# Three dense and five gathered memory heads instead of four and four, with three row slots, three table slots and masks in quarters

### What does this kernel compute?

```python
def _pk(x, Wq_pk, pk_keys):                       # 8 heads, 64 keys a side, 4096 slots a head
    q = (x @ Wq_pk).reshape(b, n, P, HEADS, DIM_KEY).transpose(2, 0, 1, 3, 4)
    sim = jnp.einsum('pbnhd,pkhd->pbnhk', q, pk_keys)
    scores, idx = jax.lax.top_k(sim, PK_TOPK)
    index = (idx[0][..., :, None] + (idx[1] * NUM_KEYS)[..., None, :]).reshape(b, n, HEADS, 256)
    score = (scores[0][..., :, None] + scores[1][..., None, :]).reshape(b, n, HEADS, 256)
    final_scores, pk_idx = jax.lax.top_k(score, 16)
    return jax.nn.softmax(final_scores, axis=-1), jnp.take_along_axis(index, pk_idx, axis=-1)
# ffn: every token and head gets its own key and value row, then causal attention over them
k = jnp.einsum('bnhk,bnhkd->bnhd', kv_scores, keys_table[ind])      # 16 rows of 64
v = jnp.einsum('bnhk,bnhkd->bnhd', kv_scores, values_table[ind])
sim = jnp.where(causal, jnp.einsum('bihd,bjhd->bhij', q, k), neg)
out = jnp.einsum('bhij,bjhd->bhid', jax.nn.softmax(sim, axis=-1), v)
```

### What was edited?

The split of the heads becomes three dense and five gathered. Row slots are numbered through over tiles (`q = SPARSE * i + g`), with three of them; table slots also go through, with three instead of four; the mask of a dense head is made in four pieces of 16 x 64 instead of two of 32 x 64. The map from chosen candidates to row numbers handles all five gathered heads at once. The sizes of the three-part scores shrink from 512 to 384, and the durations that `plan` works with are changed to suit.

```diff
-DENSE = 4
+DENSE = 3
 SPARSE = HEADS - DENSE
-RING = 2
+RING = 3
 KEPT = 3
-STREAM = 4
+STREAM = 3
...
-HALVES = 2
+HALVES = 4
...
-GROUPS = 4
-TOP_STAGES, MAP_STAGES = 2 * HEADS // GROUPS, 3 * SPARSE // GROUPS
+TOPS = 4
+TOP_STAGES = 2 * HEADS // TOPS
...
-    + SPARSE // GROUPS * [ops(dve=2.2), ops(dve=1.9), ops(dve=3.8)] + [ops(dve=0.7, act=0.5), ops(dve=0.8)]
+    + [ops(dve=2.8), ops(dve=2.4), ops(dve=4.5)] + [ops(dve=0.7, act=0.5), ops(dve=0.8)]
...
-        ops(pe=0.95, act_=0.75), ops(pe=0.95) if n % (CHUNKS // HALVES) else ops(pe=0.95, dve_=1.4))] \
+        ops(pe=0.95, act_=0.75), ops(pe=0.95) if n % (CHUNKS // HALVES) else ops(pe=0.95, dve_=0.8))] \
...
                     for c in range(CHUNKS):
-                        r = c % STREAM
+                        r = (g * CHUNKS + c) % STREAM
...
                     for g in range(SPARSE):
-                        if g % GROUPS == 0:
+                        if g == 0:
                             pool.wait_ge(rows_chosen, 1)
                             pool.sem_inc(rows_chosen, -1)
-                        pool.wait_ge(slot_free[g % RING], 1)
-                        pool.sem_inc(slot_free[g % RING], -1)
+                        q = SPARSE * i + g
+                        pool.wait_ge(slot_free[q % RING], 1)
+                        pool.sem_inc(slot_free[q % RING], -1)
                         for r in range(TOPK):
                             pool.indirect_dma_start(
-                                out=rows[:, g % RING, r, :], out_offset=None, in_=kv_table,
+                                out=rows[:, q % RING, r, :], out_offset=None, in_=kv_table,
...
-                copy(part[:, 0, :], lifted[:], part_high)
+                copy(part[:, 0, :], lifted[:, 0:DENSE * P], part_high)
...
-                for k in range(SPARSE // GROUPS):
-                    group = slice(k * GROUPS, (k + 1) * GROUPS)
-                    step(V.tensor_copy(fin_t[:], fin_p[:, group, :].rearrange("p g r -> p r g")))
-                    hot4 = hot.rearrange("p c (r g) -> p c r g", g=GROUPS)
...
+                step(V.tensor_copy(fin_t[:], fin_p[:].rearrange("p g r -> p r g")))
+                hot4 = hot.rearrange("p c (r g) -> p c r g", g=SPARSE)
...
-                    slot = rows[:, g % RING, :, :]
+                    q = SPARSE * i + g
+                    slot = rows[:, q % RING, :, :]
...
-                    dve.sem_inc(slot_free[g % RING], 1)
+                    dve.sem_inc(slot_free[q % RING], 1)
```

More of the change, by code:

```diff
@@ L295, in build @@
         causal = sb("causal", [P, P], BF16)
-        places = sb("places", [P, CAND, GROUPS], U16)
+        places = sb("places", [P, CAND, SPARSE], U16)
         head_off = sb("head_off", [P, HEADS])
@@ L345, in build @@
         fin_p = sb("fin_p", [P, SPARSE, TOPK], U16)
-        fin_t = sb("fin_t", [P, TOPK, GROUPS], U16)
-        work = sb("work", [P, TOPK * DENSE * KEYS], U16)
-        hot = work[:, 0:CAND * TOPK * GROUPS].rearrange("p (c k) -> p c k", c=CAND)
+        fin_t = sb("fin_t", [P, TOPK, SPARSE], U16)
+        work = sb("work", [P, CAND * TOPK * SPARSE], U16)
+        hot = work[:, 0:CAND * TOPK * SPARSE].rearrange("p (c k) -> p c k", c=CAND)
         sims2 = work[:].bitcast(F32)[:, 0:2 * HEADS * KEYS].rearrange("p (g k) -> p g k", k=KEYS)
@@ L353, in build @@
             "p (g c) -> p g c", c=CAND)
-        row_f = sb("row_f", [P, TOPK * GROUPS])
+        row_f = sb("row_f", [P, TOPK * SPARSE])
         w_sum = sb("w_sum", [P, HEADS])
         w_inv = sb("w_inv", [P, KEPT, HEADS])
-        row_i = sb("row_i", [P, KEPT, SPARSE // GROUPS, TOPK, GROUPS], U32)
+        row_i = sb("row_i", [P, KEPT, TOPK, SPARSE], U32)
         row_w = sb("row_w", [P, KEPT, HEADS, TOPK])
@@ L368, in build @@
         above = sb("above", [P, KEPT, DENSE, 2, KEYS])
-        part = sb("part", [P, 3, BANK], BF16)
+        part = sb("part", [P, 3, DENSE * P], BF16)
         closed = sb("closed", [P, 2, KEYS // HALVES, KEYS], BF16)
         weight = sb("weight", [P, 2, BANK])
-        left = weight[:, 1, :]
+        left = weight[:, 1, 0:DENSE * P]
         table = sb("table", [P, STREAM, BANK])
@@ L615, in _ @@
                     for g in range(SPARSE):
-                        if g % GROUPS == 0:
+                        if g == 0:
                             pool.wait_ge(rows_chosen, 1)
                             pool.sem_inc(rows_chosen, -1)
-                        pool.wait_ge(slot_free[g % RING], 1)
-                        pool.sem_inc(slot_free[g % RING], -1)
+                        q = SPARSE * i + g
+                        pool.wait_ge(slot_free[q % RING], 1)
+                        pool.sem_inc(slot_free[q % RING], -1)
                         for r in range(TOPK):
                             pool.indirect_dma_start(
-                                out=rows[:, g % RING, r, :], out_offset=None, in_=kv_table,
+                                out=rows[:, q % RING, r, :], out_offset=None, in_=kv_table,
                                 in_offset=bass.IndirectOffsetOnAxis(
-                                    ap=row_i[:, i % KEPT, g // GROUPS, r, g % GROUPS:g % GROUPS + 1], axis=0),
-                            ).then_inc(rows_landed[g % RING], 16)
+                                    ap=row_i[:, i % KEPT, r, g:g + 1], axis=0),
+                            ).then_inc(rows_landed[q % RING], 16)
         @block.tensor
@@ L1004, in gather @@
                 for g in range(SPARSE):
-                    use = (SPARSE // RING) * i + g // RING + 1
-                    act.wait_ge(rows_landed[g % RING], b * (PER_USE * (SPARSE // RING) * NT) + PER_USE * use)
+                    q = SPARSE * i + g
+                    act.wait_ge(rows_landed[q % RING], b * (PER_USE * (SPARSE * NT // RING)) + PER_USE * (q // RING + 1))
                     act.sem_inc(rows_seen, 1)
@@ L1011, in gather @@
                     for r in range(TOPK):
-                        row = rows[:, g % RING, r, :]
+                        row = rows[:, q % RING, r, :]
                         last = nc.scalar.activation(row, row, ACT.Copy, scale=row_w[:, i % KEPT, g, r:r + 1])
@@ L1252, in by_key @@
             def by_key(w, fold):
-                both = work[:].rearrange("p (r k) -> p r k", k=DENSE * KEYS)
+                both = work[:, 0:TOPK * DENSE * KEYS].rearrange("p (r k) -> p r k", k=DENSE * KEYS)
                 flat = [P, TOPK * DENSE, KEYS // 2, 2]
-                step(V.tensor_tensor(work[:].rearrange("p (r k t) -> p r k t", k=KEYS // 2, t=2),
+                step(V.tensor_tensor(work[:, 0:TOPK * DENSE * KEYS].rearrange("p (r k t) -> p r k t", k=KEYS // 2, t=2),
                                      code[:, w, :, :, :].rearrange("p r g t -> p (r g) t").unsqueeze(2).broadcast_to(flat),
@@ L1281, in select @@
                 yield
-                for g in range(0, 2 * HEADS, GROUPS):
-                    top16(sims, sims2, top_v, top_i, range(g, g + GROUPS))
+                for g in range(0, 2 * HEADS, TOPS):
+                    top16(sims, sims2, top_v, top_i, range(g, g + TOPS))
                     yield
@@ new lines, in select @@
+                step(V.tensor_copy(fin_t[:], fin_p[:].rearrange("p g r -> p r g")))
+                hot4 = hot.rearrange("p c (r g) -> p c r g", g=SPARSE)
+                step(V.tensor_tensor(hot4, fin_t[:].unsqueeze(1).broadcast_to([P, CAND, TOPK, SPARSE]),
+                                     places[:].unsqueeze(2).broadcast_to([P, CAND, TOPK, SPARSE]), ALU.is_equal))
+                yield
+                step(V.tensor_tensor(hot4, hot4, cand_i[:].unsqueeze(2)
+                                     .broadcast_to([P, CAND, TOPK, SPARSE]), ALU.mult))
@@ new lines, in select @@
+                yield
+                half = CAND // 2
+                step(V.tensor_tensor(hot[:, 0:half, :], hot[:, 0:half, :], hot[:, half:CAND, :], ALU.add))
+                rest = half - half // 2
+                step(V.tensor_tensor(hot[:, rest - half // 2:rest, :], hot[:, rest - half // 2:rest, :],
+                                     hot[:, rest:half, :], ALU.add))
+                step(V.tensor_reduce(row_f[:], hot[:, 0:rest, :].rearrange("p c k -> p k c"), AX.X, ALU.add))
+                V.tensor_tensor(row_i[:, kept, :, :], row_f[:].rearrange("p (r g) -> p r g", g=SPARSE),
+                                head_off[:, 0:SPARSE].unsqueeze(1).broadcast_to([P, TOPK, SPARSE]),
+                                ALU.add).then_inc(rows_chosen, 1)
@@ L1391, in lookup @@
                 dve.sem_inc(part_high, -1)
-                V.tensor_tensor(left, lifted[:], part[:, 0, :], ALU.subtract).then_inc(part_left, 1)
+                V.tensor_tensor(left, lifted[:, 0:DENSE * P], part[:, 0, :], ALU.subtract).then_inc(part_left, 1)
                 yield
@@ L1503, in _ @@
             dve.sem_inc(masks_ready_dve, -1)
-            step(V.tensor_copy(places[:], cand_v[:, 0, :].unsqueeze(2).broadcast_to([P, CAND, GROUPS])))
```

(1 more changed line is left out.)

### What does the profiler show before the change?

How to read it: one execution, slowest core, us unless ns; L and a number is a source line. 1 busy time by engine, 2 the same in 40 slices (tenths; PEclk the granted TensorE clock), 3 DMA queues, 4 the chain that set the end, 5 groups by cost and what they waited for, 6 DMA issues and landing times. The chain is left out here.

```text
span 5584.4 us, 117033 instructions
## 1 busy us (share of the span) xinstructions
PE 4553.9 (82%) x38688; PEld 3932.1 (70%) x38688; DVE 3301.0 (59%) x13079; ACT 2434.6 (44%) x6089; POOL 2410.9 (43%) x2326
## 2 busy tenths in 40 slices
PE   3458788888888788888888878888888878888996
PEld 2457677777777677777778767777777767777874
DVE  3666566665656566666555656666566656666321
ACT  1234444544444344445444444454444444554531
POOL 1443545444444344536443354544443544554400
PEclk9678788997998888889799878899789878998985
DMA  1223333333333333323333333333322333333410
GB/s 26 77 78 97 88 88 87 89 88 72 86 86 91 85 91 91 93 81 97 77 79 99 88 88 90 90 88 90 74 82 82 96 88 93 99 97 88 99 52 1
DMA packets 285121, 465.03 MB, mean 83 GB/s; under 512 B 99296, under 2 KB 99872, under 8 KB 284512
## 3 DMA queue, kind: packets, MB, share of 16 engines
q1 hardware_dynamic: 205472, 304.93, 19.3%
q0 software_dynamic: 73856, 151.27, 11.1%
q10 hardware_dynamic: 5184, 1.18, 0.1%
HBM read 455.98 MB, written 1.18 MB: 82 GB/s over the span
## 5 line engine op out<-in xcount | busy, mean ns | idle before, releaser
L622 POOL DMA_INDIRECT rows<-kv_table,row_i x2304 | 2391.7, 1038 | 2901.3 <-POOLq L620 2179.0
L1034 ACT ACTIVATE weight<-lifted_ps 128x512 f32<-128x512 f32 x1152 | 686.1, 596 | 1713.7 <-ACTq L1033 1704.5
L783 PE MATMUL lifted_ps<-part,spread 128*128 128x128 bf16 x13824 | 1272.3, 231 | 164.9 <-PEq L773 97.5
L760 PE MATMUL found_ps<-table,weight 128*128 128x128 f32 x9216 | 1365.5, 294 | 8.5 <-PEq L755 7.6
L783 PEld LDWEIGHTS lifted_ps<-part,spread 128*128 128x128 bf16 x13824 | 1073.7, 105 | 230.6 <-issue 197.2
L760 PEld LDWEIGHTS found_ps<-table,weight 128*128 128x128 f32 x9216 | 1206.6, 204 | 29.6 <-issue 17.7
L785 PE MATMUL lifted_ps<-barred,closed 128*128 128x128 bf16 x4608 | 1064.1, 231 | 0.0
L1013 ACT ACTIVATE rows<-rows,row_w 128x128 f32<-128x128 f32 x2304 | 700.5, 390 | 238.1 <-ACTq L1010 238.0
L1366 DVE TENSOR_TENSOR rows<-rows 128x1024 f32<-128x1024 f32 (+2 forms) x432 | 337.1, 780 | 262.4 <-DVEq L1363 218.9
L785 PEld LDWEIGHTS lifted_ps<-barred,closed 128*128 128x128 bf16 x4608 | 481.6, 105 | 0.9 <-issue 0.8
L650 PE MATMUL heads_ps<-kT,qmT 64*128 64x512 f32 (+3 forms) x960 | 456.8, 588 | 31.1 <-PEq L823 16.2
(11 more groups left out here) (207 smaller groups left out, 5415.3 us busy)
## 6 DMA issues: line engine op xcount, KB each, us to landing
table<-slots SPq DMA_DIRECT2D x1152, 256.0 KB
rows<-kv_table,row_i POOLq DMA_INDIRECT x2304
out<-outt ACTq DMA_DIRECT2D x36, 32.0 KB
patch<-x_in SPq DMA_DIRECT2D x64, 16.0 KB, 2.3
w_s<-w SPq DMA_DIRECT2D x2, 256.0 KB, 4.3
posb<-pos SPq DMA_DIRECT2D x1, 256.0 KB, 2.9
b_s<-b SPq DMA_DIRECT2D x1, 256.0 KB, 7.1
keys_bd<-keysT SPq DMA_DIRECT2D x16, 8.0 KB, 1.6
```

Source lines behind the costliest of these rows:

```text
L622: pool.indirect_dma_start(out=rows[:, g % RING, r, :], out_offset=None, in_=kv_table, in_offset=bass.IndirectOffsetOnAxis(ap=row_i[:, i % ...
L760: last = mm(found[:, g * P:(g + 1) * P], weight[:, n % 2, m * P:(m + 1) * P], table[:, n % STREAM, m * P:(m + 1) * P], start=(c + m == 0), ...
L783: mm(o, s, part[:, w, g * P:(g + 1) * P], start=(w == 0), stop=False)
L1034: nc.scalar.activation(weight[:, n % 2, :], lifted[:], ACT.Exp).then_inc(weight_ready, 1)
```

### What were the times without the change?

| | |
|---|---|
| time, median of 3 runs | 5592.7 us (5592.59 to 5594.13) |
| profiled execution | 5586.47 us, span 5584.4 us |
| TensorE busy (matmul) | 4553.9 us, 82% of the span |
| TensorE weight loads | 3932.1 us, 70% (beside the matmuls) |
| VectorE busy | 3301.0 us, 59% |
| ScalarE busy | 2434.6 us, 44% |
| GpSimd busy | 2410.9 us, 43% |
| mean granted TensorE clock | 0.847 of full speed |
| read from HBM | 455.98 MB, 82 GB/s |

### What was predicted before the run?

The prediction took TensorE, busy 85% of a tile, to bound the loop, not the wait for gathered rows. Removing 605 us of its work, less a quarter for waits and clock, left a 450 us gain: 5140 us, range 4970 to 5320.

### Did it help?

New time over old: 0.9733, so faster.

The changed kernel takes 5443.99 us (median of four runs, 5433.11 to 5457.07) against 5593.41 us before on the same chip: a ratio of 0.9733, with a 95% interval of 0.9712 to 0.9755. The prediction said 5140 us, at most 5320. The profiled execution took 5433.11 us, its span is 5431.1 us.

The account below looks back on a forecast made before the run.

Parts of the forecast that it names:

- the work taken away: Masked lookup on TensorE: one dense head less removes 8 chunks x 36 tiles x 2.1 us = 605 us.
- The sign: Whole kernel: predicted faster with chance 0.92, same 0.03, slower 0.05.
- I take off a quarter of the gain: TensorE: fewer lookup chunks fill fewer softmax waits, lowering the clock, and light tiles slow the pace; gain cut to 450 us.
- what is added falls on engines with room: Per tile: ScalarE +1.5 us, VectorE near zero, GpSimd 80 gathers instead of 64, 108 us, under the tile's time.
- the third slot: Row slots of the gather: a third one lets GpSimd run ahead; no time of its own given.
- that the gather becomes the bound: Rival on GpSimd: 180 heads x (21.6 + 15.1) us make 6610 us; doubted, no separate chance, slower 0.05.

### Why was the prediction wrong, and where it was right?

**Right: the work taken away.** The prediction put a chunk of the dense lookup at 1.84 us at the higher clock, so 288 chunks at 530 us; the trace shows TensorE's work at 2.4 GHz fall from 3890 to 3337 us, by 553. The sign was right too: the kernel is faster, at 0.9733 of its time.

**Wrong: "I take off a quarter of the gain" for the lower clock and the unfilled waits.** This is the term that was mis-sized. 400 of the 553 us, 72%, came back: 287 us because TensorE ran longer at 1.2 GHz (2458 instead of 1823 us of the span, 176 falls instead of 137), and 113 us as idle time. In the prediction's own terms, of 605 us at the mean clock it took off 155, and it should have taken off some 455. The prediction priced the removed chunks at the mean clock and took that mean for a given. But the chunks were what TensorE did while it waited for layer norms, softmaxes and row sums; with a quarter of them gone it stands longer (1143 instead of 1030 us), and what runs after the clock has fallen takes nearly twice as long: a chunk's eight found matmuls 2.07 us instead of 1.11. That the clock hangs on these waits is shown: with 9912 matmuls that add zeros put ahead of them, the changed kernel did as much work as the kernel before, at a clock of 0.87 to 0.88 instead of 0.78, and took 5357 us instead of 5444. With the same filling in the kernel before, which had more work to bridge its waits, it took 5622 us, 0.6% more than without.

**Wrong: "what is added falls on engines with room".** The prediction counted busy time: 1.5 us a tile more on ScalarE, near zero on VectorE, GpSimd under the tile's time. The busy times came out no higher than that, or nearly (ScalarE 2434.6 to 2413.8 us, VectorE 3301.0 to 3330.4); what failed is the step from room on an engine to no cost. With the fifth gather left out, the changed kernel took 5206 us, so the fifth gather alone costs 238 us, 6.6 us a tile, though no engine is full. It acts on TensorE through its waits: in the profiled executions, which lie 201 us apart, it stands for 127 us of loss at the lower clock (824 to 951) and 87 us of idle time (1056 to 1143), and so for about half of the 400 us. With its rows fetched but not summed, the kernel took 5355 us: some 149 us come with the fetching and the waits for it, some 89 us with the arithmetic. How the 149 us divide between ScalarE's wait for rows (42.9 us without, 118.9 us with), the new order of the pieces and GpSimd wasn't settled.

**The main cause, then.** The change took 553 us of work off TensorE and got 153 us of time in the profiled executions, because TensorE is bound by its waits and its clock as much as by its work: some 186 us were given back by the missing dense work as such (seen with the fifth gather left out), and the other 214 by the fifth gather. The first of these is in truth larger, since the new buffers and masks saved time of their own. Against a kernel that has them and the old split, the split alone took 564 us of work off and got 84 us: 267 us were given back without the fifth gather, and 214 by it.

**Left out of the sum: the buffers and masks.** With four dense and four gathered heads, but three row slots, three table slots and masks in quarters, the kernel took 5528 us, 1.0% under the one before, with 64 us less of idle time on TensorE in its profiled execution; with the masks in halves again the changed kernel took 5520 us, 1.4% over the changed one. The prediction gave these parts no time; of the third slot it said that it lets GpSimd run ahead. That the forecast missed by no more owes something to this gain. The masks' waits of TensorE did grow (64.6 to 130.1 us), which looked like a cost; set back, they fell to 47.7 us, and the waits for the heads' softmax rose by 130 us. How much each of the three parts saves wasn't measured.

**Rightly doubted: that the gather becomes the bound** (6610 us, if each head kept its wait of 15.1 us for a slot). GpSimd's waits for slots fell to 1309 us, 7.3 us a head: they were GpSimd being ahead.

### What carries over to other kernels?

Work that is taken off TensorE is worth its time at the higher clock only if TensorE doesn't wait instead; read off the granted clock, ask which work stood between the waits, and look at what is lost behind each wait as well as at the wait. Work moved to an engine that is 44% busy isn't free if that engine also runs the small pieces that TensorE waits for: ask what is planned behind it. A test that separates the clock from the work is cheap: put matmuls that change nothing ahead of the waits.

### What did the runs show of the hardware that was not expected?

More matmuls made a kernel faster: 31% more instructions on TensorE, 1.6% less time, as the time at 1.2 GHz fell from 2458 to 1491 us of the span. The price of a lookup chunk nearly doubles between the levels. Its 16 lifting matmuls take 0.89 us, 56 ns each, at the higher one (2728.66 to 2729.55 us before the change). At the lower one they take 1.71 us, 107 ns each, as in this piece of TensorE's timeline of the kernel before, where the next matmuls follow at once:

```profile
2693.82 0.53 PE L783 MATMUL lifted_ps<-part,spread 128*128 128x128 bf16 x3
...
2695.53 1.33 PE L662 MATMUL heads_ps<-ident,heads_probs 128*128 128x128 f32 x8
```

The Trainium skill, page "TensorE: Matmul & The Clock Gate", section "Part 1: The HAM clock gate (the "warmup" mystery)", gives 56 and 107 ns from one matmul of 128 columns to the next at the two levels of the clock; this case's timelines agree.
